# A four-layer graph network: orders of work per engine, with elu, 1/sum, the gate and one s2 row computed in other ways

### Which function is being tuned?

```python
h = relu(layernorm(x)); x = x + L0(h, adj)   # one head: e = leaky(s1 + s2^T), masked softmax, elu(attn @ (h @ w))
h = relu(layernorm(x)); x = x + L1(h, adj)   # 8 heads of 32: masked softmax(q k^T / sqrt(32)) @ v, relu, @ Wo
h = relu(layernorm(x)); x = x + L2(h, adj)   # 8 heads: leaky(s_i + s_j), masked softmax, @ h, elu
h = relu(layernorm(x))                       # 8 heads: c = masked softmax(q k^T / sqrt(32)) @ v
gate = sigmoid(concat(c, h) @ Wg.T + bg)
x = x + gate * h + (1 - gate) * c
```

### What was edited?

Each engine gets its own written table of steps, and every ring is dealt in the order of the engine that fills it. MOVERS, EDGES and LEAKS are drawn anew. elu becomes max(z, 0) + min(exp(z), 1) with ScalarE's exponential straight from z; the two missing -1 are added in layer 1's y. The repeat of 1/sum over 32 columns goes from VectorE to GpSimd. At the gate, GpSimd adds relu(h) to x, VectorE no longer adds c to x, and the gate's factor is (tanh - 1)/2 in place of (tanh + 1)/2. The gate's bias product has 128 rows (3 filled, the others zero) in place of 3. The s2 row of the second graph in layer 0 comes from four transposes of a broadcast column of `val` in place of four 512-column products with w0 and ht. The step `lk` is folded into `e`. The tables are cut here, and so are waits rewritten for the new orders.

```diff
-TABLE = """
-w0:0 ht:0.0 stats:0 norm:0 ht:0.1 mask:0.0 s2:0 v0:0.0 e:0.0 stats:1 norm:1 v0:0.1 v0:0.2 ht:1.0 mask:0.1 e:0.1
-v0:0.3 ht:1.1 tr:0.0 e:0.2 lk:1.0 mask:1.0 mask:1.1 e:0.3 s2:1 v0:1.0 tr:0.1 v0:1.1 v0:1.2 pv0:0.0 e:1.0 e:1.1
...
+TABLES = {
+    "pe": """
+w0:0 ht:0.0 ht:0.1 v0:0.2 v0:0.3 v0:0.1 v0:0.0 s2:0 ht:1.0 ht:1.1 v0:1.3 v0:1.2 v0:1.0 tr:0.1 v0:1.1 tr:0.0 s2:1
+pv0:0.1 tr:0.2 pv0:0.0 tr:0.3 pv0:0.2 tr:1.0 pv0:0.3 tr:1.2 pv0:1.0 tr:1.1 pv0:1.2 pv0:1.1 ht:2.0 tr:1.3 ht:2.1
+qk:2.0.0 qk:2.0.1 pv0:1.3 vp:2.0 vp:2.1 sc:2.1 sc:2.9 sc:2.0 sc:2.8 sc:2.2 tr:2.1 sc:2.3 qk:2.1.0 sc:2.4 tr:2.9
...
+    "act": """
+tr:7.5 ht:0.0 ht:0.1 v0:0.2 v0:0.3 v0:0.1 v0:0.0 s2:0 ht:1.0 ht:1.1 v0:1.3 e:0.1 v0:1.2 v0:1.0 e:0.0 v0:1.1 e:0.2
+tr:0.0 s2:1 e:0.3 pv0:0.1 tr:3.6 e:1.0 pv0:0.0 e:1.2 elu:0.0 pv0:0.2 tr:1.0 pv0:0.3 tr:2.2 tr:2.4 elu:0.1 e:1.1
...
+    "dve": """
+tr:2.5 stats:0 norm:0 tr:2.13 w0:0 tr:0.0 stats:1 tr:7.29 tr:7.17 norm:1 tr:6.17 mask:0.0 tr:3.18 e:0.1 e:0.0
+mask:0.1 e:0.2 pv0:0.1 tr:0.1 mask:1.0 mask:1.1 e:0.3 tr:7.30 e:1.0 tr:0.2 tr:6.5 pv0:0.0 e:1.2 pv0:0.3 pv0:0.2
...
+    "pool": """
+stats:0 stats:1 stats:2 bias:0 stats:3 rb:2.0 rb:2.1 stats:4 rs:4 rt:4 xp:4 xb:4.3 xb:4.0 xb:4.2 xb:4.1 rb:3.0
+pc:4.0 pc:4.1 pc:4.3 pc:4.2 pc:4.4 pc:4.5 pc:4.6 pc:4.7 stats:6 rb:3.1 stats:5 rs:5 rt:5 xp:5 xb:5.0 xb:5.1 xb:5.2
+xb:5.3 xh:6.1 pc:5.0 pc:5.1 pc:5.2 pc:5.3 pc:5.4 pc:5.6 pc:5.5 pc:5.7 rb:6.0 xh:6.0 stats:7 rb:6.1 xh:7.1 rb:7.0
+rb:7.1 xh:7.0
...
-ORDER = [read(token) for token in TABLE.split()]
+ORDERS = {engine: [read(token) for token in table.split()] for engine, table in TABLES.items()}
 MOVERS = {
-    0: "aaad",
+    0: "addd",
     1: "aaad",
-    2: "aaddaaaaadaadddaddaaadaaddaaadad",
-    3: "adaaadadaadddaaaaadaaaaaaaaaaada",
-    6: "aaaaddaadddadddaaaaaaaaaaaddadda",
-    7: "ddaaaaaaaaddaaadaaadaaadaaadadda",
+    2: "aadddaadaadadaddadaadaadaaddddaa",
+    3: "aaaaaaddaadaaaaadaaaaaaaadaadada",
+    6: "aaaaaaaaaaaaaaaaaaaaaaadaadaaaaa",
+    7: "dadaadaaaaddadadaaddaadaaaaddaad",
 }
-EDGES = {4: "ddadddad", 5: "dadadada"}
-LEAKS = {0: "dddd", 1: "addd"}
-DELAY = {
-    "pe": {"ad": 7, "bc": -2, "bias": 3, "ch": 1, "cols": 2, "e": -2, "elu": 11, "elu2": 1, "ga": 3, "gate": 1,
...
+EDGES = {4: "dadddddd", 5: "dddddddd"}
+LEAKS = {0: "daaa", 1: "adaa"}
...
-PLACE = {step: n for n, step in enumerate(ORDER)}
-assert len(PLACE) == len(ORDER)
-assert all(PLACE["e", v, NT - 1] < PLACE["elu", v, 0] for v in range(GRAPHS))
-def engine_order(engine):
-    late = DELAY.get(engine, {})
-    return sorted(ORDER, key=lambda s: PLACE[s] + late.get(s[0], 0))
-ORDERS = {engine: engine_order(engine) for engine in ("sp", "pe", "act", "dve", "pool")}
...
-        bias3 = sb("bias3", [3, D], BF16)
+        bias3 = sb("bias3", [P, D], BF16)
         power = sb("power", [P, NT])
         ident = sb("ident", [P, P])
         ident_b = sb("ident_b", [P, P], BF16)
-        ones = sb("ones", [3, P], BF16)
+        ones = sb("ones", [P, P], BF16)
...
+                if kind == "rb":
+                    pool.wait_ge(S["rinv_ready"], done("rinv_ready", ("ri", *step[1:])))
+                    last = previous(v, step[2])
+                    if last is not None:
+                        pool.wait_ge(S["ot_ready"], done("ot_ready", ("no", *last)))
+                    else:
+                        pool.wait_ge(S["bias_ready"], done("bias_ready", ("bias", 0)))
+                    each = rinv[:, :, :].rearrange("p t (h o) -> p (t h) o", o=1).broadcast_to([P, 16, DK])
+                    gp.tensor_copy(rb[:, :].rearrange("p (a d) -> p a d", d=DK), each).then_inc(S["rep_ready"], 1)
+                if kind == "xh":
+                    half = slice(2 * step[2], 2 * step[2] + 2)
+                    pool.wait_ge(S["normed"], portion("normed", ("norm", v), NT - 1, NT))
+                    gp.tensor_scalar(ez[g][:, half, :], hn[g][:, half, :], 0.0, None, op0=ALU.max).then_inc(link_pool, 1)
+                    pool.wait_ge(link_pool, w.next_link())
+                    gp.tensor_tensor(x[g][:, half, :], ez[g][:, half, :], x[g][:, half, :], ALU.add)\
+                        .then_inc(S["xh_ready"], 1)
...
-                if kind == "lk" and leaks(step):
-                    t = step[2]
-                    score = ("e",) + step[1:]
-                    buf = probs[turn(score, SCORES) % RING]
-                    act.wait_ge(S["v_ready"], done("v_ready", ("v0", v, t)))
-                    act.wait_ge(S["scores_moved"], done("scores_moved", score))
-                    sc.activation(buf[:, :], buf[:, :], ACT.Prelu, bias=val[g][:, t, D:D + 1], alpha=SLOPE0)\
-                        .then_inc(S["leaky_ready"], 1)
                 if kind == "e":
                     t = step[2]
                     buf = probs[turn(step, SCORES) % RING]
+                    act.wait_ge(S["scores_moved"], done("scores_moved", step))
                     if leaks(step):
-                        act.wait_ge(S["leaky_ready"], done("leaky_ready", ("lk",) + step[1:]))
-                    else:
-                        act.wait_ge(S["scores_moved"], done("scores_moved", step))
+                        act.wait_ge(S["v_ready"], done("v_ready", ("v0", v, t)))
+                        sc.activation(buf[:, :], buf[:, :], ACT.Prelu, bias=val[g][:, t, D:D + 1], alpha=SLOPE0)\
+                            .then_inc(link_act, 1)
+                        act.wait_ge(link_act, w.next_link())
                     sc.activation(buf[:, :], buf[:, :], ACT.Exp, bias=small[g][:, 4 + t:5 + t],
                                   accum_out=small[g][:, 8 + t:9 + t]).then_inc(S["probs_ready"], 1)
                 if kind == "sc":
@@ -745,18 +783,23 @@
...
-                    act.wait_ge(S["elu_min"], done("elu_min", step))
-                    sc.activation(ez[g][:, half, :], ez[g][:, half, :], ACT.Exp).then_inc(S["elu_exp"], 1)
+                    if layer(v) == 2:
+                        act.wait_ge(S["z2_ready"], done("z2_ready", ("z2", v)))
+                    else:
+                        act.wait_ge(S["z_ready"], done("z_ready", *tiles("pv0", v)[half]))
+                        act.wait_ge(S["scores_moved"], done("scores_moved", *tiles("e", v)))
+                    sc.activation(ez[g][:, half, :], z[g][:, half, :], ACT.Exp).then_inc(S["elu_exp"], 1)
                 if kind == "gate":
...
-                    dve.wait_ge(S["probs_ready"], done("probs_ready", ("sc", v, 16 * b + 15)))
-                    vec.reciprocal(rinv[:, :, :], sums[g][:, b, :, :]).then_inc(link_dve, 1)
-                    if step == users("ri")[0]:
-                        dve.wait_ge(S["bias_ready"], done("bias_ready", ("bias", 0)))
-                        dve.sem_inc(carried, 1)
-                    dve.wait_ge(link_dve, w.next_link())
-                    rep = rinv[:, :, :].rearrange("p t (h o) -> p (t h) o", o=1).broadcast_to([P, 16, DK])
-                    vec.tensor_copy(rb[:, :].rearrange("p (a d) -> p a d", d=DK), rep).then_inc(S["rinv_ready"], 1)
+                    dve.wait_ge(S["probs_ready"], done("probs_ready", *tiles("sc", v)[16 * b:16 * b + 16]))
+                    last = previous(v, b)
+                    if last is not None:
+                        dve.wait_ge(S["rep_ready"], done("rep_ready", ("rb", *last)))
+                    vec.reciprocal(rinv[:, :, :], sums[g][:, b, :, :]).then_inc(S["rinv_ready"], 1)
                 if kind == "no":
...
-                    vec.tensor_tensor(half, bank[:, :].rearrange("p (t d) -> p t d", t=2), half, ALU.add)\
-                        .then_inc(S["x_ready"], 1)
+                    vec.scalar_tensor_tensor(out=half, in0=bank[:, :].rearrange("p (t d) -> p t d", t=2), scalar=-2.0,
+                                             in1=half, op0=ALU.add, op1=ALU.add).then_inc(S["x_ready"], 1)
...
-                    event, last = ("z2_ready", ("z2", v)) if L == 2 else ("z_ready", ("pv0", v, 2 * step[2] + 1))
-                    dve.wait_ge(S[event], done(event, last))
-                    vec.tensor_scalar(ez[g][:, half, :], z[g][:, half, :], 0.0, None, op0=ALU.min)\
-                        .then_inc(S["elu_min"], 1)
+                    if L == 2:
+                        dve.wait_ge(S["z2_ready"], done("z2_ready", ("z2", v)))
+                    else:
+                        dve.wait_ge(S["z_ready"], done("z_ready", *tiles("pv0", v)[half]))
                     vec.scalar_tensor_tensor(out=x[g][:, half, :], in0=z[g][:, half, :], scalar=0.0,
                                              in1=x[g][:, half, :], op0=ALU.max, op1=ALU.add).then_inc(S["relu_ready"], 1)
                 if kind == "elu2":
                     half = slice(2 * step[2], 2 * step[2] + 2)
                     dve.wait_ge(S["elu_exp"], done("elu_exp", ("elu",) + step[1:]))
                     dve.wait_ge(S["relu_ready"], done("relu_ready", ("elu",) + step[1:]))
```

(129 more changed lines are left out.)

175 lines of the change are left out of this document (111 added, 64 removed), and 15 rows, old and new, of the table DELAY.

### What did one profiled run look like?

One profiled execution on the slowest core, in us unless ns is written; L12 is line 12 of the kernel. 1 busy time (PEld: TensorE's weight loads), 2 busy tenths in 40 slices (PEclk: granted clock), 3 DMA queues, 4 the chain that ended last, 5 costly groups with the idle time before them and its releaser, 6 DMA issues.

```text
span 312.9 us, 7485 instructions; the slowest of 8 cores (310.5 to 312.9 us)
## 1 busy us (share of the span) xinstructions
PE 292.9 (94%) x2652; PEld 223.0 (71%) x2652; DVE 258.3 (83%) x650; ACT 221.3 (71%) x526; POOL 68.0 (22%) x121
## 2 busy tenths in 40 slices
PE   7979997999999999999979899999886999999994
PEld 7758855687677778698755668578765577777863
DVE  3599895999988789999994599999979778967654
ACT  1357751899997588957875199885798669889630
POOL 2100070100000226438710014616861000000000
PEclk9999997999999999999999999999999999999999
DMA  6991005363360082000000710063000080800011
GB/s 170 270 281 53 0 3 124 78 138 65 67 138 2 9 193 69 2 3 3 3 2 2 164 38 2 0 135 71 2 2 1 21 182 2 186 22 31 2 36 67
DMA packets 14938, 20.68 MB, mean 66 GB/s; under 512 B 2355, under 2 KB 7734, under 8 KB 14902
## 3 DMA queue, kind: packets, MB, share of 16 engines
q1 hardware_dynamic: 14902, 20.20, 27.2%
HBM read 6.56 MB, written 1.05 MB: 24 GB/s over the span
## 4 chain that ended last, share of the span: by engine, by line
PE 69%; DVE 13%; POOL 6%; issue 5%; DMA 4%; SPq 2%; ACT 1%; DVEq 0%; POOLq 0%
PE ptrans L1179 16%; PE pscore L1172 8%; PE pmisc L1142 8%; PE pout L1207 7%; PE pmisc L1134 6%; PE ptrans L1284 4%; DMA probs_t<-in_adj 3%; PE pmisc L1187 3%; PE pmisc L1267 3%; PE pscore L1258 2%; PE pmisc L1258 2%; POOL vx L634 2%; PE pmisc L1221 2%; PE pmisc L1103 1%; POOL diff L632 1%
## 5 line engine op out<-in xcount | busy, mean ns | idle before, releaser
L739 ACT ACTIVATE probs<-probs,shift 128x512 f32<-128x512 f32 x128 | 91.4, 720 | 10.4 <-DVE shift L882 10.2
L882 DVE CUSTOM_DVE_ANT_0 probs<-pscore,mask 128x512 f32<-128x512 f32 x128 | 83.4, 684 | 9.2 <-issue 4.2
L1179 PE MATMUL ptrans<-ident,probs 128*128 128x128 f32 x544 | 79.2, 274 | 6.6 <-ACT probs_t L748 4.1
L1179 PEld LDWEIGHTS ptrans<-ident,probs 128*128 128x128 f32 x544 | 63.6, 141 | 25.0 <-issue 12.8
L748 ACT ACTIVATE probs_t<-ptrans 128x512 f32<-128x512 f32 x85 | 49.6, 593 | 13.7 <-PE ptrans L1179 12.9
L1172 PE MATMUL pscore<-stack 96*128 96x512 f32 x128 | 53.2, 468 | 2.0 <-DVE edges L970 0.7
L552 POOL TENSOR_TENSOR rstd<-vare,power 128x4 f32<-128x4 f32 x8 | 8.1, 1016 | 125.1 <-DVE vare L831 125.1
L437 DVE COPY probs_t<-ptrans 128x512 f32<-128x512 f32 x43 | 29.2, 685 | 6.5 <-PE ptrans L1179 6.4
L1207 PE MATMUL pout<-probs_t,val 128*32 128x256 f32 x480 | 29.0, 382 | 0.4 <-DVE ot L910 0.4
L970 DVE SCALAR_TENSOR_TENSOR edges<-pscore,steep_sj,edge_t 128x512 bf16<-128x512 f32 x40 | 27.0, 739 | 0.1
L1172 PEld LDWEIGHTS pscore<-stack 96*128 96x128 f32 x128 | 22.3, 190 | 6.2 <-issue 2.2
(11 more groups left out here) (154 smaller groups left out, 476.0 us busy)
## 6 DMA issues: line engine op xcount, KB each, us to landing
stack<-split SPq DMA_DIRECT2D x96, 128.0 KB, 2.4
probs_t<-in_adj SPq DMA_DIRECT2D x4, 512.0 KB, 11.8
x<-in_x SPq DMA_DIRECT2D x4, 256.0 KB, 5.1
result<-hn SPq DMA_DIRECT2D x3, 256.0 KB, 2.1
w_v<-in_wv SPq DMA_DIRECT2D x2, 256.0 KB, 8.6
w_qk<-in_wg SPq DMA_DIRECT2D x1, 512.0 KB, 5.1
ot<-in_w0t SPq DMA_DIRECT2D x1, 256.0 KB, 4.2
w_s<-in_w SPq DMA_DIRECT2D x1, 256.0 KB, 5.7
```

The lines of the kernel that those rows point to most:

```text
L739: sc.activation(buf[:, :], buf[:, :], ACT.Exp, scale=-1.0, bias=shift[g][:, step[2]:step[2] + 1], accum_out=sums[g][:, b, t, head:head + 1 ...
L882: vec.tensor_tensor_reduce(out=probs[turn(step, SCORES) % RING][:, :], in0=pscore[turn(step, SCORE_BANKS) % 3][:, :], in1=mask[g][:, t, :] ...
L1179: last = nc.tensor.transpose(dst[:, P * c:P * c + P], src[:, P * c:P * c + P], ident[:, :])
```

### What were the times without the change?

| what | before |
|---|---|
| time, median of 3 (lowest to highest) | 313.79 us (313.58 to 314.09) |
| profiled execution, slowest core: span | 312.9 us |
| TensorE matmuls, busy | 292.9 us (94%) |
| VectorE, busy | 258.3 us (83%) |
| ScalarE, busy | 221.3 us (71%) |
| GpSimd, busy | 68.0 us (22%) |
| granted TensorE clock, mean of the profiled core | 0.995 |

### What did the forecast say?

TensorE was taken to set the pace, busy 292.9 of 312.9 us. From 313.8 us, 1.3 (s2 row), 3.0 (orders and relief) and 0.3 (gates) were subtracted, giving 309.2 us, range 303.5 to 314.0.

### What happened to the run time?

About level: a run takes 0.38% less time than it did.

The kernel after took 313.13 us (median of 11 executions, 312.06 to 314.67), the kernel before beside it 314.21 us (median of 11). The ratio is 0.9962, with a 95% interval of 0.9945 to 0.9979: 0.38% faster, about 1.2 us, a quarter of what was forecast. Later ratios are also taken against the kernel before, run on the same chip as each experiment. A few executions, longer and with a lower granted clock on one or both dies, are left out of every ratio, and of the median of the kernel with the new orders and the old arithmetic, which they would move by 0.8 us.

A forecast was written before the change was run, and what follows sets the result against it.

The forecast's parts named there:

- GpSimd takes on repeats and relu additions, with room: 68.0 us busy: GpSimd, busy 68.0 us of the 312.9 us span, was said to have room for the repeats of 1/sum and relu additions.
- -0.3 us in the sum: At the gates: the forecast subtracted 0.3 us from the kernel's time.
- The 3.0 us for the orders and VectorE's relief: Separate engine orders and relief close about 3 of TensorE's 20 idle us, little in the first 20 us or tail.
- Relief of VectorE counts only where TensorE waits for it: Taking work off VectorE helps only in stretches like 40 to 50 us, where TensorE was busy 7.01 of 10 us.
- The 1.3 us from making the second graph's s2 row by transposes: Second graph's s2 row: four products of 1.72 us become four transposes of 0.44, so 1.3 us leave TensorE.
- VectorE down by 10 us, ScalarE by 7: Estimated falls in work: VectorE about 10 us less and ScalarE about 7 us less, mostly off the path.

### Why the forecast missed: a smaller gain than 4.6 us

**The outcome and its main cause.** The change made the kernel 0.38% faster, about 1.2 us, where 4.6 us were forecast. The time itself, 313.13 us, lies inside the range given, but that range (303.5 to 314.0 us) reached up to no change at all, so this says little; the size of the gain was four times too large. What kept the gain small is the gate's new form, in which GpSimd adds relu(h) to x. The forecast let it win 0.3 us. It lost about 2.4 us: with that part alone put back to VectorE's addition of c, and all the rest of the change kept, the kernel took 310.33 us against 313.78 for the kernel before, 1.15% faster, about 3.6 us (the intervals of the two runs allow 1.5 to 3.3 us for the loss).

The records show how. VectorE's two relus of elu in the second graph's layer 2 took 2.28 us while GpSimd added, and 1.30 us with GpSimd quiet; the first alone was stretched, from a median of 0.69 us to 1.68, and so it was on all eight cores. They are in the chain ahead of layer 3's norm, a stretch of 7.5 us (228.2 to 235.7) in which VectorE scores nothing and TensorE runs out of banks. The statistics ahead of layer 3's norm began 0.9 us earlier without the collision (232.0 against 232.9 us, mean of the cores). The core means then show another 0.6 us at the end. They go with a granted clock that stayed at 1.00 at 230 to 250 us on all eight cores, where it fell on four of eight in the kernel after: from those statistics to the end, the four cores with the fall needed 77.0 to 77.2 us and the other four 75.5 to 76.1. That is 1.5 us for the mean of the cores and 2.0 for the slowest (310.6 against 308.6 us); why the collision goes with the clock's fall was not shown.

The Trainium skill, GPSIMD Engine Reference, section Specifications, says that GpSimd's SBUF interfaces are shared with VectorE, with contention for VectorE instructions that have two SBUF inputs or run in a two-port mode. The trace agrees: the slowed relu reads hn and x, both in SBUF. It also shows a case that was not slowed: VectorE's product of two SBUF tensors took 1.23 us beside GpSimd's operation with one input, and 1.23 us without it.

**The step that failed: "GpSimd takes on repeats and relu additions, with room: 68.0 us busy".** The forecast took GpSimd's share of busy time for room, and its sum gave the new work there no cost. The relu additions cost 0.77%, as said: this is the term that failed, -0.3 us in the sum and +2.4 measured. A kernel other than the one forecast shows the same error in another form. With all of the new arithmetic but the old common order, the repeat of 1/sum stood in GpSimd's queue behind the eight heads of layer 2 and behind a step that waited 7.30 us for VectorE: TensorE waited 10.9 us for two repeats, and the kernel took 326.56 us against 314.55. With the repeat alone left on VectorE the same kernel took 314.56 against 314.22 (ratio 0.9993). GpSimd was quarter-busy and still the wrong place at the wrong moment, once for what stood ahead in its queue and once for what ran beside it on VectorE.

**The 3.0 us for the orders and VectorE's relief: about right in size, wrong in its cause.** Without the gate's new form the kernel gained 3.6 us. Less 0.9 us for the s2 row, told below, that leaves about 2.7 us, an estimate from differences of ratios. But the forecast gave it mainly to the separate orders, and these do not win it: the new orders and the new split with the old arithmetic were 1.27% slower than the kernel before (318.36 us against 314.55). The orders and split win only together with the arithmetic. One use of theirs is that a step that changes engine can be given its place there: on GpSimd a repeat of 1/sum ran at 132.91 us, ahead of the heads of layer 2, where with the old order it ran at 162.40, behind them.

**Relief of VectorE counts only where TensorE waits for it: right in direction.** With the new orders kept and elu alone computed as before (316.52 us against 313.78), the gain of the new elu comes to 1.2%, about 3.7 us, as much as its eight minima took on VectorE (3.8 us); z, minimum, exponential and sum stand in a row ahead of a norm. The repeat of 1/sum was of the same size on VectorE (3.6 us) and its move worth 0.2%, within the measurement (313.97 us against 314.22 with it back on VectorE). The wait that VectorE caused at 46 to 49 us (2.7 us) did go: TensorE was busy for 9.80 of 10 us at 40 to 50 us, from 7.01.

**The 1.3 us from making the second graph's s2 row by transposes: right within the measurement.** With the four products put back the kernel took 314.30 us, a ratio of 0.9991, 0.3% or 0.9 us more than the change; TensorE's timeline has 1.72 us for the products and 0.58 for the transposes, and the core means of the profiled pair show 1.3 us at the end.

**VectorE down by 10 us, ScalarE by 7: both too much.** VectorE fell by 3.9 us and ScalarE by 3.5. Part of VectorE's gap is slower unchanged work: a product and a subtraction of layer 2 went from means of 590 and 852 ns to 778 and 948 ns, and the relu from 751 to 808 ns, 2.7 us in all (8 x 188 + 8 x 96 + 8 x 57 ns). The rest of both gaps was not followed.

**A second toll was not in the sum: where the clock falls.** Before, the granted clock fell at 43 to 60 us, about TensorE's wait of 2.7 us, on seven of eight cores, and on no core from 60 to 300 us. After, it fell at 150 to 170 us on two cores, at 230 to 250 us on four, and on two cores in neither; those two ended first (308.0 and 308.1 us, the others at 309.2 to 310.6). One core with a fall at 230 to 250 us needed 77.0 us from the start of layer 3's statistics to its end (233.6 to 310.6), one without 75.8 (232.2 to 308.0), so about 1.2 us, and the time is that of the slowest core. In the Trainium skill, TensorE: Matmul & The Clock Gate, section Part 1: The HAM clock gate (the "warmup" mystery), the throttled state of 1.2 GHz is the default and activity releases it to 2.4 GHz. The windows agree with two levels: before, the stretch of 51 to 53 us had a granted clock of 0.50, that of 57 to 59 us 1.00. They don't show which waits bring it: before, TensorE was busy for 18.2 of 22 us at 228 to 250 us and kept 1.00 on all cores; after, with 19.3 to 20.1, it fell on four of them.

**What stays open.** Undone one at a time in the kernel after, elu (+1.2%), the repeat (+0.2%) and the gate (-0.8%) add up to +0.6%; undone together, with the bias on 3 rows, they came to +1.65% (1.0127 against 0.9962). Whether the missing 1% is the bias's rows or the parts meeting each other was not tried. Nor was the share of single table entries.

### What carries over to other kernels?

Before work goes to an engine with a low busy share, ask two things of the trace: what stands ahead of it in that engine's queue when it is needed, and what other engines run at that moment in the chain that sets the time. Here a few additions of 1.3 us on a GpSimd with a low busy share took 2.8 us of work off VectorE and still lost 2.4 us of the kernel's time: one of them met a VectorE operation in the chain to a norm and stretched it by 1.0 us. When a change bundles orders and arithmetic, undo the parts one at a time from the new kernel: an order fitted to one arithmetic says little with another, and a part that loses hides behind those that win.

### What did the runs show of the hardware?

GpSimd's two-input add (128x512, 1.3 us) held VectorE up nearly for its own length. A VectorE relu with two SBUF inputs, started 0.18 us behind it, took 1.68 us in place of 0.69, on all eight cores. A normalisation with one tile as input took 1.45 us in place of 0.41 beside it, in the kernel with the new arithmetic, the old order and the repeat on VectorE. Beside GpSimd's one-input maximum VectorE's product of two SBUF tensors stayed at 1.23 us. A lower granted clock at a place where TensorE waits anyway is cheap: before, one core without it ran from layer 1's first to its second statistics in 19.7 us and one with it in 20.2, half a microsecond; the same kind of fall in the dense last stage went with 1.2 us. With one score tile moved ahead in VectorE's order, TensorE's wait of 1.97 us in the last stage became three of 1.0, 0.5 and 0.5 us, and the clock did not stay up: it fell there on all eight cores.
